# GpSimd clears the probabilities above the diagonal in the second attention, in place of mask products on TensorE

## The chip, the cores and the metric

The kernel runs on one core of a Trainium2 chip. The metric is the device time of one execution in microseconds, the median of several runs. The engines are TensorE (PE in the profile; its weight loads are PEld), VectorE (DVE), ScalarE (ACT), GpSimd (POOL) and SyncE (SP), each with its own queue in order, and they wait for each other through semaphores.

## What is computed

```python
x = x + attn_a(layernorm(x))      # causal attention with relative position bias
x = x + ffn(layernorm(x))         # 8 experts, top 2, and one shared
x = x + attn_b(layernorm(x))      # causal attention: the stage that changes
x = x + ffn(layernorm(x))

def attn_b(x):                    # x: (8, 512, 128), 16 heads of 8
    q, k, v = heads(x @ Wq + bq), heads(x @ Wk + bk), heads(x @ Wv + bv)
    scores = einsum('bhqd,bhkd->bhqk', q, k) * DH ** (-0.5)
    causal = tril(ones((t, t), dtype=bool))
    scores = where(causal, scores, -inf)
    ctx = einsum('bhqk,bhkd->bhqd', softmax(scores, axis=-1), v)
    return ctx @ Wp + bp
```

## The kernel before

Four stages follow each other: attention `a`, experts `f`, attention `m`, experts `g`. Both attentions are the function `attention`; names in a trace carry the stage's letter. `relative` is true in `a` and false in `m`, and `tables` is `RelativeTables` or `CausalTables` accordingly.

An attention goes through steps b = -2 to 8, written out in full, each with 16 heads h. In step b the heads of batch b have their probabilities made, while the rows of batch b+1 are searched for their maxima and q and k of batch b+2 are prepared. Per head:

- PE (`products`, L688 and L694) multiplies q and k twice. The column products (keys on partitions, only blocks on or below the diagonal, 1280 queries in all) go into three banks `col_ps`; the row products of the next batch go into three banks `row_ps`. Each bank is written again only when its reader is through with the head before: ACT for `col_ps` (`exp_done`), DVE for `row_ps` (`row_read`).
- After all of a head's products PE adds the masks (`add_bias`, L314): four products of the identity and `keymask`, one for each diagonal block of 128 x 128, which add -1e30 above the diagonal. Only then does `col_full` count up.
- ACT (`probabilities`, L806) takes exp of the three banks into `prob`, eight buffers for eight heads, fp32. The row maximum is already in the product, as extra rows of q.
- DVE (`maxima`, L930) adds `rowmask` to the row products and takes the maximum of each row.
- PE (`values`, L714) multiplies the probabilities of four heads by v, with a column of ones for the sums, 16 products. This stands after the products of heads 4, 8 and 12, and, for a batch's last group, after those of head 0 of the next step. It waits for `exp_done`.

Between heads PE also does one "use" of the single bank `work` (`SLOTS`): transposes and projections for x, q, k, v, the context and the gate, each read by ACT or DVE before the next.

POOL has no part in a head. Its step is written as one run: `normalise(m)` for batch m = b+2 (waits for DVE's `ln_mv`), `low_of_x(m)`, the four remainders of q and k (L565; ACT rounds them to bf16 in three parts, POOL subtracts), the output bias (L573), `normalise_rows(b-1)` for the gate (L606 to L615), and `rank(b-1)` (L630 to L635). In stage `m` the first steps also gather the experts' rows for the residual (`gather_rows`, L653, one indirect DMA for each block of 128 rows): 20 at the end of step -1, and in step 0 eight after `low_of_x` and 16 after the bias. DVE adds them (`mix`).

`prob` holds, for each head, the key blocks 0, 1, 3 and 2 one after the other, with as many queries each as lie on or below the diagonal; `PCOL` says where each begins, and its first 128 columns are the diagonal block.

## Time and profile before

| | us |
|---|---|
| median of 3 runs | 1512.77 (1510.51 to 1513.0) |
| profiled execution, its own time | 1505.37 |
| its span, first to last instruction | 1503.0 |
| busy in the span: PE, DVE, ACT, POOL | 1163.0, 1021.0, 832.9, 659.5 |
| mean granted TensorE clock | 0.886 |

Stage `m` lies between about 768 and 1210 us of the span, its steps with probabilities (0 to 7) between 816 and 1188. Steps 1 to 5 are alike, to a hundredth of a microsecond in places, since nothing in them depends on data. A busy time says how long an engine had instructions under way; what a step costs is read from who waits for whom. In an order of time, `xN` joins N instructions of one line, and the brackets give the idle time of the engine before the row and what ended it.

### The profile page before, as it was taken

Reading aid. Unit: us, or ns where it says so; the run is one execution under the profiler, and the core shown is the slowest. Engines: PE = TensorE matmul, PEld = TensorE weight load, DVE = VectorE, ACT = ScalarE, POOL = GpSimd, SP = SyncE. Lnnn points to the kernel's source line nnn. Section 1 sums busy time; section 2 is a strip of 40 time slices with the busy share of each in tenths; the row PEclk is TensorE's granted clock in tenths of the full one; section 3 lists DMA queues with packets and bytes.
Section 4 is the critical chain, followed back from the end, with each engine's and each line's share of the span. In section 5 each row is a group of like instructions: output and inputs, shape, how many; then the busy total and the mean of one; then the engine's idle time right before and its main releaser. Section 6 shows DMA issues by size and latency. Waiting matters only on the chain. (4 is left out here: it accounts for less than half of the span.)

```text
span 1503.0 us, 28124 instructions
## 1 busy us (share of the span) xinstructions
PE 1163.0 (77%) x9830; PEld 712.9 (47%) x9830; DVE 1021.0 (68%) x3410; ACT 832.9 (55%) x1652; POOL 659.5 (44%) x789
## 2 busy tenths in 40 slices
PE   1388998989884779979336788898898725999983
PEld 0134444444443657858212344444444323887862
DVE  5488888888614846747369778888974155676773
ACT  2127777766552756747222566677656314776861
POOL 3113456454113377720256644434511126773276
PEclk9999999999986889989755789999999755999996
DMA  4835545556003116886255324443320043888423
GB/s 122 138 65 139 138 127 147 137 135 152 33 16 114 41 43 207 242 169 202 76 112 117 94 52 89 103 103 82 84 44 24 8 154 52 248 260 209 154 65 93
DMA packets 120776, 172.44 MB, mean 115 GB/s; under 512 B 23350, under 2 KB 90486, under 8 KB 117366
## 3 DMA queue, kind: packets, MB, share of 16 engines
q1 hardware_dynamic: 109500, 149.40, 37.0%
q0 software_dynamic: 9984, 20.47, 7.7%
q8 instruction: 78, 1.28, 0.4%
q10 hardware_dynamic: 1152, 0.79, 0.3%
q14 instruction: 62, 0.51, 0.1%
HBM read 111.82 MB, written 58.77 MB: 114 GB/s over the span
## 5 line engine op out<-in xcount | busy, mean ns | idle before, releaser
L930 DVE CUSTOM_DVE_ANT_0 a_row_ps<-a_row_ps,a_rowbias 128x512 f32<-128x512 f32 (+3 forms) x512 | 233.8, 524 | 51.4 <-PE a_row_ps L694 33.1
L930 DVE CUSTOM_DVE_ANT_0 m_row_ps<-m_row_ps,m_rowmask 128x512 f32<-128x512 f32 (+3 forms) x512 | 233.8, 524 | 40.5 <-PE m_row_ps L694 40.2
L806 ACT ACTIVATE m_prob<-m_col_ps 128x512 f32<-128x512 f32 (+1 forms) x384 | 174.5, 529 | 93.0 <-PE m_col_ps L314 92.9
L806 ACT ACTIVATE a_prob<-a_col_ps 128x512 f32<-128x512 f32 (+1 forms) x384 | 174.5, 529 | 85.2 <-PE a_col_ps L269 85.0
L694 PE MATMUL a_row_ps<-a_ks,a_qs 64*128 64x512 bf16 (+3 forms) x512 | 126.0, 331 | 53.7 <-DVE a_rowmax L930 28.7
L694 PE MATMUL m_row_ps<-m_ks,m_qs 64*128 64x512 bf16 (+3 forms) x512 | 129.3, 337 | 46.0 <-DVE m_rowmax L930 27.0
L688 PE MATMUL m_col_ps<-m_qs,m_ks 64*128 64x512 bf16 (+3 forms) x512 | 119.8, 319 | 28.3 <-ACT m_prob L806 19.2
L1620 DVE TENSOR_TENSOR f_hl<-f_hid,f_hh 128x512 fp32r<-128x512 f32 x124 | 92.4, 769 | 66.1 <-ACT f_hh L1451 64.5
L688 PE MATMUL a_col_ps<-a_qs,a_ks 64*128 64x512 bf16 (+3 forms) x512 | 115.4, 313 | 22.6 <-ACT a_prob L806 14.3
L1620 DVE TENSOR_TENSOR g_hl<-g_hid,g_hh 128x512 fp32r<-128x512 f32 x124 | 83.4, 694 | 45.2 <-ACT g_hh L1451 43.3
L1250 POOL DMA_INDIRECT f_xg<-x_rows,f_index x92 | 90.7, 986 | 38.7 <-issue 26.8
L653 POOL DMA_INDIRECT m_yg<-y_rows,slotu x64 | 63.3, 989 | 100.7 <-POOLq L86 82.4
L1250 POOL DMA_INDIRECT g_xg<-x_rows,g_index x92 | 89.8, 976 | 34.6 <-issue 27.7
L1265 POOL DMA_INDIRECT g_room<-y_rows,slotu x64 | 62.2, 972 | 63.8 <-DMA y_rows<-g_yrow 44.6
L714 PE MATMUL m_out_ps<-m_prob,m_vaug 128*32 128x512 f32 (+3 forms) x1024 | 87.8, 489 | 1.3 <-ACT m_prob L806 1.3
L714 PE MATMUL a_out_ps<-a_prob,a_vaug 128*32 128x512 f32 (+3 forms) x1024 | 84.3, 473 | 1.3 <-ACT a_prob L806 1.3
L694 PEld LDWEIGHTS a_row_ps<-a_ks,a_qs 64*128 64x128 bf16 x512 | 39.7, 97 | 94.9 <-DVE a_rowmax L930 65.0
L694 PEld LDWEIGHTS m_row_ps<-m_ks,m_qs 64*128 64x128 bf16 x512 | 40.2, 98 | 90.8 <-DVE m_rowmax L930 68.1
L688 PEld LDWEIGHTS m_col_ps<-m_qs,m_ks 64*128 64x128 bf16 x512 | 39.7, 96 | 88.3 <-ACT m_prob L806 59.3
L688 PEld LDWEIGHTS a_col_ps<-a_qs,a_ks 64*128 64x128 bf16 x512 | 39.5, 95 | 79.7 <-ACT a_prob L806 50.8
L1469 ACT ACTIVATE f_hid<-f_hid_ps,f_bias 128x512 f32<-128x512 f32 x92 | 60.0, 690 | 25.1 <-DMA f_bias<-in_bias 16.4
L930 DVE DVE_READ_ACCUMULATOR2_ANT m_rowmax<- 128x1 f32 x512 | 72.2, 141 | 0.0
(399 smaller groups left out, 2948.9 us busy)
## 6 DMA issues: line engine op xcount, KB each, us to landing
f_w<-w_halves SPq DMA_DIRECT2D x46, 512.0 KB
g_w<-w_halves SPq DMA_DIRECT2D x46, 512.0 KB, 4.8
qk_parts<-a_qkp SPq DMA_DIRECT2D x96, 128.0 KB, 2.3
qk_parts<-m_qkp SPq DMA_DIRECT2D x96, 128.0 KB
w_halves<-a_pair SPq DMA_DIRECT2D x18, 512.0 KB, 3.4
a_qs<-qk_parts SPq DMA_DIRECT2D x16, 384.0 KB
a_ks<-qk_parts SPq DMA_DIRECT2D x16, 384.0 KB
m_qs<-qk_parts SPq DMA_DIRECT2D x16, 384.0 KB
```

Source lines behind the costliest of these rows:

```text
L653: nc.gpsimd.indirect_dma_start(out=yg[:, n % YG, r, k, :], out_offset=None, in_=yrows, in_offset=bass.IndirectOffsetOnAxis(ap=slotu[:, at: ...
L688: nc.tensor.matmul(col_ps[i][:, col:col + width], ks[mine, h, P * cblk:P * (cblk + 1)], qs[mine, h, P * cblk:P * cblk + width], start=(x = ...
L694: ins = nc.tensor.matmul(row_ps[i][:, rcol:rcol + rwidth], qs[other, h, P * rblk:P * (rblk + 1)], ks[other, h, 0:rwidth], start=True, stop ...
L714: ins = nc.tensor.matmul(out_ps[32 * t:32 * (t + 1), q0:SEQ], vaug[par][:, j, h, :], prob[h % NPB][:, pcol:pcol + SEQ - q0], start=(j == 0 ...
L806: nc.scalar.activation(prob[h % NPB][:, SEQ * i:SEQ * i + width], col_ps[i][:, 0:width], ACT.Exp).then_inc(s["exp_done"], 1)
L930: ins = nc.vector.tensor_tensor_reduce(row_ps[i][:, col:col + width], row_ps[i][:, col:col + width], bias, 1.0, MASK, ALU.add, ALU.max, ro ...
L1250: nc.gpsimd.indirect_dma_start(out=xg[i % XG][:, k, :], out_offset=None, in_=gate.rows, in_offset=bass.IndirectOffsetOnAxis(ap=index[:, n: ...
L1265: nc.gpsimd.indirect_dma_start(out=yg[:, b, r, k, :], out_offset=None, in_=yrows, in_offset=bass.IndirectOffsetOnAxis(ap=slotu[:, n:n + 1] ...
L1469: nc.scalar.activation(hid[k][:], hid_ps[k][:], ACT.Gelu, bias=bias_of(i)[:, k:k + 1]).then_inc(s["gelu_done"], 1)
L1620: nc.vector.tensor_tensor(hl[i % 2][:, k, :], hid[k][:], hh[i % 2][:, k, :].bitcast(F32), ALU.subtract).then_inc(s["h_split"], 1)
```

## The change

In stage `m` PE's four mask products per head are gone, and with them `keymask`; each bank's `col_full` counts up with the last column product into it. exp is taken of unmasked scores on and above the diagonal alike. POOL then sets the part above the diagonal of each of a head's four diagonal blocks to zero in `prob` with two `affine_select`, each over two blocks of 128 columns (`clear_corners`), once all three exps of the head are done, and counts up `cleared`. `values` waits for `cleared` of its four heads in place of `exp_done`. Stage `a` keeps its order and its waits.

POOL's other work of steps 0 to 8 is cut up and put between the heads' clears (`step_clearing`): `normalise` after head 2's, `low_of_x` (and in step 0 eight gathers) after head 4's, the remainders after heads 6, 7, 7 and 8, the bias (and in step 0 the 16 gathers) after head 9's, `normalise_rows` after head 10's, `rank` after head 15's. Since POOL's queue is in order, a head's clear waits for all that stands before it.

```diff
-    def add_bias(self, bank, col, h, width):
-        return self.nc.tensor.matmul(bank[:, col:col + P], self.identb[:], self.keymask[:], start=False, stop=True,
-                                     skip_group_check=True)
...
+            def clear_corners(b, h):
+
+                pool.wait_ge(s["exp_done"], b * (3 * H) + 3 * (h + 1))
+                tile = prob[h % NPB]
+                for at in (tile[:, 0:2 * SEQ].rearrange("p (n q) -> p n q", q=SEQ)[:, :, 0:P],
+                           tile[:, PCOL[3][0]:PCOL[3][0] + 2 * P].rearrange("p (n q) -> p n q", q=P)):
+                    ins = nc.gpsimd.affine_select(out=at, in_=at, compare_op=ALU.is_ge, fill=0.0, base=0,
+                                                  pattern=[[0, 2], [1, P]], channel_multiplier=-1)
+                ins.then_inc(s["cleared"], 1)
...
+            def step_clearing(b, like, base):
+                m, ahead = b + 2, b + 2 < NB
+                for h in range(H):
+                    if b < NB:
+                        clear_corners(b, h)
+                    if h == 2 and ahead:
+                        normalise(m)
+                    if h == 4 and ahead:
+                        low_of_x(m, number_of(like, base, "turn_x", 0))
+                        if b == 0:
+                            gather_rows(5, 0, 2)
+                    if h == 6 and ahead:
+                        remainder(m, 0, 0)
+                    if h == 7 and ahead:
+                        remainder(m, 1, 0)
+                        remainder(m, 0, 1)
+                    if h == 8 and ahead:
+                        remainder(m, 1, 1)
+                    if h == 9 and ahead:
+                        add_bias_o(m)
+                        if b == 0:
+                            for n in (6, 7):
+                                gather_rows(n, 0, 2)
+                    if h == 10 and b >= 1:
+                        normalise_rows(b - 1, None if b == 1 else earlier(like, base, "gate_turn", 0))
+                if b >= 1:
+                    rank(b - 1)
...
-                                             qs[mine, h, P * cblk:P * cblk + width], start=(x == 0), stop=False,
-                                             skip_group_check=True)
+                            ins = nc.tensor.matmul(col_ps[i][:, col:col + width], ks[mine, h, P * cblk:P * (cblk + 1)],
+                                                   qs[mine, h, P * cblk:P * cblk + width], start=(x == 0),
+                                                   stop=(not relative), skip_group_check=True)
+                            if not relative and x == len(COLBANKS[i]) - 1:
+                                ins.then_inc(s["col_full"], 1)
...
-                if has_cols:
+                if has_cols and relative:
...
-                pe.wait_ge(s["exp_done"], b * (3 * H) + 12 * (g + 1))
+                if relative:
+                    pe.wait_ge(s["exp_done"], b * (3 * H) + 12 * (g + 1))
+                else:
+                    pe.wait_ge(s["cleared"], b * H + 4 * (g + 1))
```

On POOL, in step 1, from the last remainder to the gate's rows, there stood before (`m_qk32_1` is the remainder of k, `m_gx` the gate's rows):

```order
L565 TENSOR_TENSOR m_qk32_1<-m_rest1,m_qkp1 128x512
L573 TENSOR_TENSOR resid<-resid,m_bias_o 128x128 x4
L606 TENSOR_SCALAR m_gvar<-m_gmeanvar 128x4
L608 TENSOR_TENSOR m_grstd<-m_gvar,half_power 128x4
L615 TENSOR_SCALAR m_gx<-resid,m_gmeanvar,m_grstd 128x128 x4
L630 TENSOR_TENSOR m_beats<-m_beats,gate_tri 128x256
```

Now the selects of heads 9, 10 and 11 (`m_prob1` to `m_prob3`, since eight buffers go round) stand between them:

```order
L595 TENSOR_TENSOR m_qk32_1<-m_rest1,m_qkp1 128x512
L588 AFFINE_SELECT m_prob1<-m_prob1 128x2x128
L588 AFFINE_SELECT m_prob1<-m_prob1 128x256
L601 TENSOR_TENSOR resid<-resid,m_bias_o 128x128 x4
L588 AFFINE_SELECT m_prob2<-m_prob2 128x2x128
L588 AFFINE_SELECT m_prob2<-m_prob2 128x256
L648 TENSOR_SCALAR m_gvar<-m_gmeanvar 128x4
L650 TENSOR_TENSOR m_grstd<-m_gvar,half_power 128x4
L657 TENSOR_SCALAR m_gx<-resid,m_gmeanvar,m_grstd 128x128 x4
L588 AFFINE_SELECT m_prob3<-m_prob3 128x2x128
L588 AFFINE_SELECT m_prob3<-m_prob3 128x256
```

The order of POOL's own work is the same; the clear of head 11 stands behind `normalise_rows`.

On POOL, in step 0, after `low_of_x`, before:

```order
L642 TENSOR_TENSOR m_xl<-m_xnT0,m_xh 128x512
L653 DMA m_yg<-y_rows,slotu 128x128 x8
L565 TENSOR_TENSOR m_rest0<-m_qk32_0,m_qkp0 128x512
L565 TENSOR_TENSOR m_rest1<-m_qk32_1,m_qkp1 128x512
L565 TENSOR_TENSOR m_qk32_0<-m_rest0,m_qkp0 128x512
L565 TENSOR_TENSOR m_qk32_1<-m_rest1,m_qkp1 128x512
L573 TENSOR_TENSOR resid<-resid,m_bias_o 128x128 x4
L653 DMA m_yg<-y_rows,slotu 128x128 x16
```

and now, from the last remainder of step 0 on (two heads' selects shown, the next ten follow):

```order
L595 TENSOR_TENSOR m_qk_1<-m_rest,m_qkp 128x512
L588 AFFINE_SELECT m_prob<-m_prob 128x2x128
L588 AFFINE_SELECT m_prob<-m_prob 128x256
L601 TENSOR_TENSOR resid<-resid,m_bias_o 128x128 x4
L695 DMA m_yg<-y_rows,slotu 128x128 x16
L588 AFFINE_SELECT m_prob<-m_prob 128x2x128
L588 AFFINE_SELECT m_prob<-m_prob 128x256
```

The 16 gathers stand behind head 9's clear and ahead of head 10's.

On PE, one head without values, of a steady step, before (column products L688, row products L694, masks L314, a use of `work` L745):

```order
L688 MATMUL m_col_ps<-m_qs,m_ks 128x512
L694 MATMUL m_row_ps<-m_ks,m_qs 128x512
L688 MATMUL m_col_ps<-m_qs,m_ks 128x384
L694 MATMUL m_row_ps<-m_ks,m_qs 128x384
L688 MATMUL m_col_ps<-m_qs,m_ks 128x128
L694 MATMUL m_row_ps<-m_ks,m_qs 128x128
L688 MATMUL m_col_ps<-m_qs,m_ks 128x256
L694 MATMUL m_row_ps<-m_ks,m_qs 128x256
L314 MATMUL m_col_ps<-m_keymask,identb 128x128 x4
L745 MATMUL m_work_ps<-identb,m_mparts 24x128 x4
```

and now, the end of the same head:

```order
L730 MATMUL m_col_ps<-m_qs,m_ks 128x128
L738 MATMUL m_row_ps<-m_ks,m_qs 128x128
L730 MATMUL m_col_ps<-m_qs,m_ks 128x256
L738 MATMUL m_row_ps<-m_ks,m_qs 128x256
L792 MATMUL m_work_ps<-identb,m_mparts 24x128 x4
```

Only the masks are gone; nothing else moves on PE.

## Rows read from the trace of the kernel before

**Rows 1.** Busy times by window, one steady step (columns in the first line).
```profile
core 0: us, PE busy (x) PEld busy (x) DVE busy (x) ACT busy (x) POOL busy (x), PEclk, DMA share, GB/s
928.40:972.40 44.00, 39.15 (x386) 20.18 (x386) 37.59 (x167) 31.17 (x67) 18.81 (x26) 1.00 0.39 88
```

**Rows 2.** Groups by line: busy us, mean ns | idle before, its releaser.
```profile
L806 ACT ACTIVATE m_prob<-m_col_ps 128x512 f32<-128x512 f32 (+1 forms) x384 | 174.5, 529 | 93.0 <-PE m_col_ps L314 92.9
...
L314 PE MATMUL m_col_ps<-m_keymask,identb 128*128 128x128 bf16 x512 | 54.6, 234 | 0.0
```

**Rows 3.** PE in order of time (start, us): value products, step 0 and a steady step.
```profile
828.85 2.92 PE L714 MATMUL m_out_ps<-m_prob,m_vaug 128*32 128x512 f32 x32
841.29 2.36 PE L714 MATMUL m_out_ps<-m_prob,m_vaug 128*32 128x512 f32 x32
861.10 3.85 PE L714 MATMUL m_out_ps<-m_prob,m_vaug 128*32 128x512 f32 x32
...
921.97 2.36 PE L714 MATMUL m_out_ps<-m_prob,m_vaug 128*32 128x512 f32 x32
932.54 2.36 PE L714 MATMUL m_out_ps<-m_prob,m_vaug 128*32 128x512 f32 x32
943.19 2.36 PE L714 MATMUL m_out_ps<-m_prob,m_vaug 128*32 128x512 f32 x32
955.63 2.36 PE L714 MATMUL m_out_ps<-m_prob,m_vaug 128*32 128x512 f32 x32
966.01 2.36 PE L714 MATMUL m_out_ps<-m_prob,m_vaug 128*32 128x512 f32 x32
```

**Rows 4.** DVE in order of time: the first maximum after V12.
```profile
958.94 0.70 DVE L930 CUSTOM_DVE_ANT_0 m_row_ps<-m_row_ps,m_rowmask 128x512 f32<-128x512 f32 x1 [2.11 <-PE m_row_ps L694]
```

**Rows 5.** PE in order of time: the masks ahead of V12.
```profile
955.30 0.40 PE L314 MATMUL m_col_ps<-m_keymask,identb 128*128 128x128 bf16 x4
```

**Rows 6.** POOL groups, each form apart: busy us, mean ns.
```profile
L615 POOL TENSOR_SCALAR m_gx<-resid,m_gmeanvar,m_grstd 128x128 f32<-128x128 f32 x32 | 25.0, 794 | 0.8
L660 POOL CAST a_pair<-a_pair 128x512 fp32r<-128x512 f32 x18 | 11.0, 609 | 73.2 <-DMA a_pair<-in_whole 73.2
...
L140 POOL TENSOR_SCALAR_AFFINE_SELECT ident<-ident 128x128 f32<-128x128 f32 x1 | 0.3, 287 | 0.2 <-POOL gate_tri L137 0.2
```

**Rows 7.** POOL in order of time, the steady step.
```profile
928.40 0.23 POOL L592 TENSOR_SCALAR m_var_eps<-m_meanvar 128x4 f32<-128x4 f32 x1 [5.92 <-DVE m_meanvar L888]
...
929.86 3.13 POOL L599 TENSOR_SCALAR m_xn<-resid,m_meanvar,m_rstd 128x128 f32<-128x128 f32 x4
...
947.80 1.16 POOL L565 TENSOR_TENSOR m_qk<-m_rest,m_qkp 128x512 f32<-128x512 f32 x1 [1.25 <-ACT m_qkp L859]
...
950.57 0.24 POOL L606 TENSOR_SCALAR m_gvar<-m_gmeanvar 128x4 f32<-128x4 f32 x1
...
952.04 3.13 POOL L615 TENSOR_SCALAR m_gx<-resid,m_gmeanvar,m_grstd 128x128 f32<-128x128 f32 x4
```

**Rows 8.** ACT in order of time: exps of heads 7 and 9.
```profile
941.23 1.36 ACT L806 ACTIVATE m_prob<-m_col_ps 128x512 f32<-128x512 f32 x3
...
947.63 1.35 ACT L806 ACTIVATE m_prob<-m_col_ps 128x512 f32<-128x512 f32 x3
```

**Rows 9.** POOL in order of time, step 0.
```profile
825.44 3.14 POOL L599 TENSOR_SCALAR m_xn<-resid,m_meanvar,m_rstd 128x128 f32<-128x128 f32 x4
833.54 1.27 POOL L642 TENSOR_TENSOR m_xl<-m_xnT,m_xh 128x512 fp32r<-128x512 f32 x1 [4.97 <-ACT m_xnT L823]
...
844.84 1.17 POOL L565 TENSOR_TENSOR m_rest<-m_qk,m_qkp 128x512 f32<-128x512 f32 x1
...
853.71 0.98 POOL L653 DMA_INDIRECT m_yg<-y_rows,slotu  x1
...
872.47 0.95 POOL L653 DMA_INDIRECT m_yg<-y_rows,slotu  x1 [0.30 <-issue]
```

**Rows 10.** Busy times by window in step 6 (columns as in rows 1).
```profile
1116.00:1120.00 4.00, 2.23 (x18) 0.91 (x17) 3.97 (x20) 2.27 (x6) 2.71 (x4) 1.00 0.05 14
1120.00:1124.00 4.00, 3.99 (x28) 1.43 (x32) 2.43 (x12) 1.99 (x5) 1.68 (x3) 0.57 0.01 4
```

26 lines of the change are left out of this document (16 added, 10 removed).

## Prediction

> **What bounds the kernel now.** Start with the windowed busy times of one step of the second attention [rows 1]. Between 928.40 and 972.40 us DVE is busy 37.59 of 44.00 us, PE 39.15 (its matmul ends are modelled and overlap), ACT 31.17 and POOL 18.81. No engine is full. The step is a game between PE and DVE: PE may be one head ahead of DVE, since each row bank must be read by DVE before PE writes the next head into it. Most heads go at DVE's pace. Four times per step PE also has the value products of four heads to do, and DVE runs dry: before head 13 DVE sat idle 2.11 us, waiting for PE's row product [rows 4]. All DVE idle time of the step is 44.00 - 37.59 = 6.4 us, so that is the most that a lighter PE can give per step.
>
> The second view is the list of value products, one row per group of four heads [rows 3]. I name a group by the head after whose products it stands: V4, V8 and V12 belong to heads 0 to 3, 4 to 7 and 8 to 11 of the step's batch, V0 to the last four heads of the batch before. In the steady step V0, V4, V8, V12 and the next V0 start at 921.97, 932.54, 943.19, 955.63 and 966.01: intervals of 10.57, 10.65, 12.44 and 10.38, together 44.04 us. These starts are where the change puts its new wait, so I work with intervals between them.
>
> The third view is POOL in order of time [rows 7]: it has time to spare, but it has it in the wrong pieces. Once its input is there it does the whole of `normalise` (928.40 to 929.86 + 3.13 = 932.99, 4.59 us; I count 4.60) or of `normalise_rows` (950.57 to 952.04 + 3.13 = 955.17, again 4.60 us) without a break. Today nobody on PE's path waits for POOL within such a block.
>
> **Removed.** 512 mask products of 234 ns, 54.6 us of PE, and ACT's wait for them, 92.9 us in 98 waits [rows 2]. What it is worth on the path is less. Ahead of V12 four masks take 955.63 - 955.30 = 0.33 us [rows 5, 3]; that head's row products were already paced by DVE, so only this one set lies on the path there. With PE one set (V12, V0) or two sets (V4, V8, where a head without a wait for DVE stands in between) on the path, 6 x 0.33 = 2.0 us per step is the most; V4's DVE gap is smaller than two sets, so 1.8 us. ACT's waits disappear too, but ACT waits because it is early. GpSimd also drops the memset and the select that made `keymask`, before the first head: nothing.
>
> **Added: the price of one clear.** No row shows a select over 256 columns of fp32. One over 128 columns took 287 ns, a one-input cast over 512 columns 609 ns [rows 6]. A line through both has 0.84 ns per column and 0.18 us fixed, so 0.40 us for 256 columns; two per head, 0.80 us. Bounds: two at the price of 128 columns 0.57 us, two at double that price 1.15 us per head. I take 0.80, as both rows are one-input operations like this one. 16 x 0.80 = 12.8 us on top of POOL's 18.81 is 31.6 of 44: POOL does not become full. What matters is where each clear stands in POOL's order. I add 0.1 us for a signal from engine to engine.
>
> **The new wait, interval by interval in a steady step.** PE now waits, ahead of each V, for the clear of the fourth head of its group. Behind this wait PE's queue holds everything: the values, one use of the work bank, and the next row product that DVE needs.
> V0 to V4: POOL starts `normalise` when DVE's statistics are there, 928.40 - 921.97 = 6.43 us after V0, which no mask shortens. Then 4.60 us of `normalise`, and only then head 3's clear: 6.43 + 4.60 + 0.80 + 0.10 = 11.93, against 10.57 today: +1.36 [rows 7, 3].
> V4 to V8: the last exp of head 7 ended at 941.23 + 1.36 = 942.59, 0.60 before V8 [rows 8]; now 0.90 must lie between them, +0.30, and without the masks exp comes about as much earlier. 0, within -0.1 and +0.35.
> V8 to V12: POOL's last remainder starts at 947.80, 4.61 us after V8. The remainder and `add_bias_o` last 950.57 - 947.80 = 2.77. Between them stands head 9's clear, which also waits for its exp (947.63 + 1.35 = 948.98, just as the remainder ends) [rows 8]: 0.90. Then head 10's clear 0.80, `normalise_rows` 4.60, head 11's clear 0.80, signal 0.10: 4.61 + 2.77 + 0.90 + 0.80 + 4.60 + 0.80 + 0.10 = 14.58, against 12.44: +2.14 [rows 7, 3].
> V12 to V0: POOL has only clears here, 0.80 for each head of some 2.3 us. No wait; one set of masks is gone, -0.33.
> Sum +3.17 per step, and there are five such steps (1 to 5): **+15.9 us**. With clears of 0.57 it is 1.13 + 0 + 1.45 - 0.33 = 2.25 per step, 11 us in all; with 1.15 it is 1.71 + 0.35 + 3.19 - 0.33 = 4.9, 25 us.
>
> **Step 0** has GpSimd's 24 gathers between its heads. POOL ends `normalise` at 825.44 + 3.14 = 828.58, then clears head 3: V4 at 829.48 instead of 828.85, +0.63 [rows 9, 3]. From `low_of_x` (833.54) to the first remainder (844.84) there are 11.30 us, eight gathers among them. The remainder now starts after clears of heads 5 and 6: 833.54 + 0.63 + 11.30 + 1.60 = 847.07; with 1.16 of its own and head 7's clear, V8 is at 849.1 instead of 841.29. As in the steady step, from V8 to the end of the bias is 4.61 + 2.77 + 0.90 = 8.3: the 16 gathers start at 857.4. They last 872.47 + 0.95 - 853.71 = 19.7 us and stand ahead of the clears of heads 10 and 11: 857.4 + 19.7 + 1.6 + 0.1 = 878.8 for V12, which stood at 861.10: +17.7, and -0.33 to the next V0: **+17.4 us**. Bounds 16 and 19. This is the one term that is nearly all waiting on work that the rows already show.
>
> **Steps 6 and 7** have no `normalise`, remainders or bias, but the block of `normalise_rows` between heads 10 and 11: +2.1 each at V12. Against it stand 1.8 us of masks in step 6, some 2.4 in step 7, where no row products pace PE, and the clear of the very last head ahead of the last V, +0.9. **+1 us**, within -3 and +4.
>
> **TensorE's clock.** After the stretch 1116 to 1120, in which PE was busy 2.23 of 4.00 us, the granted clock of the next 4 us was 0.57, a mix of 2.4 and 1.2 GHz [rows 10]. A V at full clock takes 2.36 us, the one at 861.10 took 3.85 [rows 3]: 1.49 more. The new wait ahead of V12 comes after heads at DVE's pace, which have lost their masks besides, so PE does less there than in that stretch. I count one slow V per steady step, 5 x 1.49 = **+7.4 us**; bounds 0 and two per step, 14.9.
> The Trainium skill ("TensorE: Matmul & The Clock Gate", Part 1) says that "the default state is throttled, and activity releases the throttle"; by that rule a lighter PE with longer waits is granted less, which speaks against this change even where the waits are short. If the rule were left aside, the sum below would be 34 instead of 42. The trace agrees [rows 10].
>
> **Sum.** 15.9 + 17.4 + 1 + 7.4 = 41.7 us. The profiled execution (1505.37, span 1503.0) would become 1547. It is 7.4 below the median of the timed runs, 1512.77, so I add the sum to the median: 1554 us. All else is as it was: the first attention keeps its own path, and both expert stages start when the attention ends.
>
> **Rivals.**
> (a) GpSimd keeps up: DVE's gaps and ACT's earlier exps swallow every new wait, and only the masks are gone. For it: POOL is busy 43% of the step, and each clear is short. Against it: the blocks of 4.60 and 19.7 us are in the order, ahead of clears that PE needs. It decides at V12: faster only if heads 10 and 11 are cleared before 955.3 in the steady step and before 861 in step 0. Then 6 x 1.8 + 2.4 + 1 = 14 us less: 1499.
> (b) The steady waits don't show but step 0 does: 1512.8 + 17, less 5 x 1.8 = 9 of masks, 1521. It needs clears that slip ahead of the blocks, that is, statistics that come later than I think.
> (c) A select costs like the tensor_scalar with two operands, 794 ns per 128 columns [rows 6]: 1.59 us for 256, 3.2 per head, 51 + 18.8 = 70 us per step: POOL becomes the bound, near 1700.
> (d) As forecast but no slow V: 1547; two per step: 1562. Both lie inside the range.
>
> **Chances.** Forecast with (d) 0.84 (clock as counted 0.45, not at all 0.2, twice 0.19), (a) 0.05, (b) 0.04, (c) 0.05, no change 0.02. Range: low end 11 + 16 - 3 + 0 = 24, 1537; high end 25 + 19 + 4 + 15 = 63, 1576. A measurement of this kernel can tell about 0.2% (3 us) from no change. Faster 0.05, same 0.03, slower 0.92.
>
> **What would show it.** Right: L314's products gone; 256 selects of about 400 ns; PE's value products with idle time before them, released by POOL's selects, some 14 us in step 0 ahead of V12, 1 to 2.5 us ahead of V4 and V12 later; V12's `normalise_rows` just before it; the steady step at 47 to 49 us; PE clock under 1 in the steady steps. Wrong: steady step under 44 us (a); selects over 0.6 us (c); values waiting for ACT rather than POOL; DVE's maxima slower than before beside the selects, which I cost at nothing.

## The result, and the profile after

| | before | changed |
|---|---|---|
| median, us | 1511.64 (1503.14 to 1513.0, 4 runs) | 1563.69 (1557.26 to 1566.26, 4 runs) |
| ratio, with its 95% interval | | 1.0348 [1.0317, 1.0379] |
| profiled execution, its span, us | 1505.37, 1503.0 | 1566.26, 1564.4 |
| mean granted TensorE clock | 0.886 | 0.852 |

The changed kernel is slower by 3.5%, 52 us. The forecast was 1554 us with a range of 1537 to 1576. (The kernel before has one timed run more here than the forecast started from, which takes its median from 1512.77 to 1511.64 us.)

The groups of the changed kernel's profile that answer to [rows 2] show the select's price and the new wait (busy us, mean ns of one | idle time before, its releaser):

```profile
L588 POOL TENSOR_SCALAR_AFFINE_SELECT m_prob<-m_prob 128x256 f32<-128x256 f32 x256 | 98.0, 408 | 142.7 <-ACT m_prob L853 141.2
L761 PE MATMUL m_out_ps<-m_prob,m_vaug 128*32 128x512 f32 (+3 forms) x1024 | 111.6, 594 | 44.5 <-POOL m_prob L588 44.5
```

The masks are gone, 256 selects of 408 ns stand on POOL, and PE's value products have 44.5 us of idle time before them that POOL ends. Where that time lies is told by PE in order of time, which answers to [rows 3]: the groups V4, V8, V12 and V0 of step 0, then the same of one steady step with its own V0 ahead (start, duration, [wait <- who ended it]):

```profile
835.72 3.83 PE L761 MATMUL m_out_ps<-m_prob,m_vaug 128*32 128x512 f32 x32 [2.10 <-POOL m_prob L588]
856.00 3.93 PE L761 MATMUL m_out_ps<-m_prob,m_vaug 128*32 128x512 f32 x32 [7.18 <-POOL m_prob L588]
886.89 3.85 PE L761 MATMUL m_out_ps<-m_prob,m_vaug 128*32 128x512 f32 x32 [14.53 <-POOL m_prob L588]
900.01 4.10 PE L761 MATMUL m_out_ps<-m_prob,m_vaug 128*32 128x512 f32 x32
...
1002.78 3.92 PE L761 MATMUL m_out_ps<-m_prob,m_vaug 128*32 128x512 f32 x32
1016.12 2.38 PE L761 MATMUL m_out_ps<-m_prob,m_vaug 128*32 128x512 f32 x32 [0.25 <-POOL m_prob L588]
1026.99 2.36 PE L761 MATMUL m_out_ps<-m_prob,m_vaug 128*32 128x512 f32 x32 [0.54 <-POOL m_prob L588]
1041.07 4.50 PE L761 MATMUL m_out_ps<-m_prob,m_vaug 128*32 128x512 f32 x32 [1.80 <-POOL m_prob L588]
1054.01 3.91 PE L761 MATMUL m_out_ps<-m_prob,m_vaug 128*32 128x512 f32 x32
```

Two things are to be read here. In step 0 the three waits add up to 23.8 us. In the steady step they add up to only 2.59 us, and yet the step takes 1054.01 - 1002.78 = 51.23 us in place of 44.04: the waits are the smaller part of what it lost. The durations tell of the other part: V12 takes 4.50 us where [rows 3] has 2.36, and both V0 take 3.9 where it has 2.36.

Busy times by window, one for each of the four intervals and one for the whole step, answer to [rows 1] (the third number from a row's end, 0.76 in the first, is the granted clock):

```profile
core 0: us, PE busy (x) PEld busy (x) DVE busy (x) ACT busy (x) POOL busy (x), PEclk, DMA share, GB/s
1002.78:1016.12 13.34, 11.53 (x82) 5.31 (x81) 9.86 (x45) 6.49 (x15) 9.18 (x18) 0.76 0.23 34
1016.12:1026.99 10.87, 9.20 (x79) 3.92 (x79) 9.84 (x46) 8.57 (x19) 5.47 (x10) 1.00 0.08 22
1026.99:1041.07 14.08, 9.97 (x84) 4.51 (x85) 11.30 (x48) 10.22 (x22) 12.47 (x22) 0.85 0.70 160
1041.07:1054.01 12.94, 11.75 (x81) 4.96 (x81) 6.76 (x29) 5.97 (x13) 3.70 (x10) 0.76 0.24 70
1002.78:1054.01 51.23, 42.45 (x324) 18.70 (x323) 37.76 (x167) 31.24 (x67) 30.83 (x59) 0.83 0.33 75
```

PE has 324 products in the step where it had some 388, and is busy longer, 42.45 us in place of 39.15, at a clock of 0.83 in place of 1.00. DVE has much the same work, 37.76 us against 37.59, and its idle time has risen from 6.4 to 13.5 us. The largest piece of that stands before the first maximum after V12, and answers to [rows 4], which had 2.11 us there:

```profile
1047.18 0.70 DVE L977 CUSTOM_DVE_ANT_0 m_row_ps<-m_row_ps,m_rowmask 128x512 f32<-128x512 f32 x1 [6.62 <-PE m_row_ps L738]
```

POOL in order of time answers to [rows 7]. The first row begins the block of `normalise` ahead of V4, 7.95 us after V0; the forecast had it at 6.43. Ahead of V12 the gate's rows (L648 to L657) go through in one piece, from 1035.68 to 1040.28, and head 11's select stands behind them:

```profile
1010.73 0.23 POOL L634 TENSOR_SCALAR m_var_eps<-m_meanvar 128x4 f32<-128x4 f32 x1
...
1034.94 0.77 POOL L588 TENSOR_SCALAR_AFFINE_SELECT m_prob<-m_prob 128x256 f32<-128x256 f32 x2
1035.68 0.23 POOL L648 TENSOR_SCALAR m_gvar<-m_gmeanvar 128x4 f32<-128x4 f32 x1
1035.99 1.05 POOL L650 TENSOR_TENSOR m_grstd<-m_gvar,half_power 128x4 f32<-128x4 f32 x1
1037.15 3.13 POOL L657 TENSOR_SCALAR m_gx<-resid,m_gmeanvar,m_grstd 128x128 f32<-128x128 f32 x4
1040.24 1.50 POOL L588 TENSOR_SCALAR_AFFINE_SELECT m_prob<-m_prob 128x256 f32<-128x256 f32 x4
```

**Where the 52 us are.** I compare stretches inside stage `m`, by the starts of the value products. From V4 of step 0 (835.72) to the last V0 (1248.80) there are 413.1 us, where the kernel before has 359.1 (828.85 to 1187.98): 54 us more. They divide like this:

| stretch | before | changed | more |
|---|---|---|---|
| V4 of step 0 to its V0 | 46.2 | 64.3 | 18.1 |
| the five steps 1 to 5 | 226.7 | 260.0 | 33.3 |
| steps 6 and 7 | 86.2 | 88.8 | 2.6 |

V4 of step 0 itself comes 1.3 us later after the start of the stage. The stage started 5.6 us later in the profiled execution, with nothing of the change ahead of it; this offset is one reason why the two profiled executions differ by 61 us and the medians by 52. Over all profiled executions below, the stage's first product on PE comes anywhere from 751.3 to 764.2 us, though no edit touches anything ahead of it. That is why what follows is read from stretches within the stage as well as from medians.

### The profile page after: what moved, and what is told of

The parts are those of the page before. It is cut to its first block and busy times, and to the rows that moved or that the text cites. A ratio compares the mean times of both kernels' runs of the same rounds, so it can differ in the third digit from the quotient of the medians.

```text
span 1564.4 us, 27353 instructions
## 1 busy us (share of the span) xinstructions
PE 1170.4 (75%) x9318; PEld 695.1 (44%) x9318; DVE 1022.3 (65%) x3410; ACT 833.0 (53%) x1652; POOL 757.2 (48%) x1043
## 5 line engine op out<-in xcount | busy, mean ns | idle before, releaser
L738 PE MATMUL m_row_ps<-m_ks,m_qs 64*128 64x512 bf16 (+3 forms) x512 | 136.5, 351 | 60.9 <-DVE m_rowmax L977 41.2
L588 POOL TENSOR_SCALAR_AFFINE_SELECT m_prob<-m_prob 128x256 f32<-128x256 f32 x256 | 98.0, 408 | 142.7 <-ACT m_prob L853 141.2
L761 PE MATMUL m_out_ps<-m_prob,m_vaug 128*32 128x512 f32 (+3 forms) x1024 | 111.6, 594 | 44.5 <-POOL m_prob L588 44.5
L730 PE MATMUL m_col_ps<-m_qs,m_ks 64*128 64x512 bf16 (+3 forms) x512 | 125.1, 331 | 13.1 <-ACT m_prob L853 5.7
L730 PE MATMUL a_col_ps<-a_qs,a_ks 64*128 64x512 bf16 (+3 forms) x512 | 115.7, 314 | 23.8 <-ACT a_prob L853 14.1
L1667 DVE TENSOR_TENSOR g_hl<-g_hid,g_hh 128x512 fp32r<-128x512 f32 x124 | 83.3, 693 | 45.6 <-ACT g_hh L1498 43.7
L1312 POOL DMA_INDIRECT g_room<-y_rows,slotu x64 | 62.3, 973 | 65.4 <-DMA y_rows<-g_yrow 46.2
L761 PEld LDWEIGHTS m_out_ps<-m_prob,m_vaug 128*32 128x32 f32 x1024 | 36.7, 140 | 118.0 <-issue 61.8
L859 ACT COPY m_osb<-m_out_ps 128x512 f32<-128x512 f32 x32 | 18.7, 585 | 118.6 <-PE m_out_ps L761 118.6
```

Of the source, the lines that this page charges most:

```text
L588: ins = nc.gpsimd.affine_select(out=at, in_=at, compare_op=ALU.is_ge, fill=0.0, base=0, pattern=[[0, 2], [1, P]], channel_multiplier=-1)
L730: ins = nc.tensor.matmul(col_ps[i][:, col:col + width], ks[mine, h, P * cblk:P * (cblk + 1)], qs[mine, h, P * cblk:P * cblk + width], star ...
L738: ins = nc.tensor.matmul(row_ps[i][:, rcol:rcol + rwidth], qs[other, h, P * rblk:P * (rblk + 1)], ks[other, h, 0:rwidth], start=True, stop ...
L761: ins = nc.tensor.matmul(out_ps[32 * t:32 * (t + 1), q0:SEQ], vaug[par][:, j, h, :], prob[h % NPB][:, pcol:pcol + SEQ - q0], start=(j == 0 ...
L859: nc.scalar.copy(osb[g % 2][:], out_ps[:]).then_inc(s["out_read"], 1)
L1312: nc.gpsimd.indirect_dma_start(out=yg[:, b, r, k, :], out_offset=None, in_=yrows, in_offset=bass.IndirectOffsetOnAxis(ap=slotu[:, n:n + 1] ...
```

## The experiments

Two questions were open. What does each of GpSimd's blocks cost, and does its place or its price cost it? And why does the clock fall: because of the new waits, because TensorE has less to do without its masks, or both? The expectations give the theories letters and say what each expects. In short, A says that TensorE waits behind GpSimd's uncut blocks and that each wait brings a spell of low clock behind it, B that the lighter TensorE loses the clock without any wait, C that work given back to TensorE brings it back, D that the waits bring it down whatever else TensorE does.

The last three columns are read from the starts of the value products, as above. Ratios are to the kernel before on the same chip; medians of different groups of runs come from different chips. Three of the kernels leave the causal mask out of the second attention, wholly or for the most part, and so do not compute the reference: masks out, no selects; short selects; and masks out, idle products.

| kernel | median us | ratio [95%] | step 0 | steps 1 to 5 | steps 6, 7 |
|---|---|---|---|---|---|
| before | 1511.64 | 1 | 46.2 | 226.7 | 86.2 |
| changed | 1563.69 | 1.0348 [1.0317, 1.0379] | 64.3 | 260.0 | 88.8 |
| changed, again | 1565.34 | 1.0331 [1.0303, 1.0358] | 64.1 | 259.9 | 88.9 |
| masks out, no selects | 1515.42 | 1.0024 [0.9994, 1.0055] | 45.4 | 240.6 | 79.8 |
| gathers spread | 1550.44 | 1.0224 [1.0191, 1.0256] | 47.1 | 258.8 | 88.7 |
| blocks cut | 1544.73 | 1.0193 [1.0157, 1.0229] | 64.9 | 241.9 | 86.7 |
| masks kept beside the selects | 1569.89 | 1.0401 [1.0344, 1.0459] | 66.9 | 257.3 | 93.7 |
| short selects | 1550.81 | 1.0280 [1.0220, 1.0339] | 63.3 | 247.8 | 87.7 |
| spread and cut | 1519.95 | 1.0056 [1.0030, 1.0083] | 45.6 | 236.2 | 86.7 |
| masks out, idle products | 1485.05 | 0.9835 [0.9784, 0.9886] | 43.7 | 216.9 | 75.9 |
| spread, cut, idle products | 1503.27 | 0.9968 [0.9948, 0.9988] | 48.0 | 218.5 | 82.4 |
| changed, idle products | 1560.20 | 1.0343 [1.0303, 1.0384] | 66.5 | 254.9 | 87.4 |
| changed, products in the wait | 1561.66 | 1.0361 [1.0320, 1.0402] | 65.7 | 252.4 | 89.4 |
| before, idle products | 1497.93 | 0.9923 [0.9896, 0.9951] | 44.5 | 222.0 | 82.9 |

### The changed kernel again

Without an edit, on the chip of the three that follow.

> The changed kernel once more, beside the others of this group. Theory A (PE waits behind POOL's uncut blocks, and each wait is followed by a spell at 1.2 GHz) and theory B (the lighter PE alone loses its clock, waits matter little) both expect 1555 to 1567 us, with a steady step of 51.2 us; a steady step that differs by more than 0.3 us would mean that the length of 51.2 hangs on something that changes from run to run.

Measured: 1565.34 us (1562.64 to 1571.22), ratio 1.0331 [1.0303, 1.0358]. The steady step from 1008.99 to 1060.20 takes 51.21 us, to 0.02 us that of the first profile. The pattern of the step is fixed, and tenths of a microsecond in it can be read.

### Masks out, and no selects

```diff
                     if b < NB:
-                        clear_corners(b, h)
...
-                if relative:
-                    pe.wait_ge(s["exp_done"], b * (3 * H) + 12 * (g + 1))
-                else:
-                    pe.wait_ge(s["cleared"], b * H + 4 * (g + 1))
+                pe.wait_ge(s["exp_done"], b * (3 * H) + 12 * (g + 1))
```

> Mask products removed, no selects at all, values wait for exp again (the part above the diagonal is left in, so the causal mask is missing from the second attention's probabilities). This is what the lighter PE is worth alone. Theory A: no V waits for POOL, steady step 42.2 us (44.04 less 1.8), full clock in it, whole kernel 12 to 16 us faster than the kernel before. Theory B: the clock falls in the steady steps even without waits (mean under 0.9 there), steady step 44 us or more, kernel no faster than before.

Measured: 1515.42 us, ratio 1.0024 [0.9994, 1.0055]. 512 products less on PE, no wait for POOL, and no gain that can be measured. PE in order of time over one steady step of this kernel, and its window:

```profile
1018.17 4.49 PE L756 MATMUL m_out_ps<-m_prob,m_vaug 128*32 128x512 f32 x32
1031.12 3.25 PE L756 MATMUL m_out_ps<-m_prob,m_vaug 128*32 128x512 f32 x32
1042.24 2.36 PE L756 MATMUL m_out_ps<-m_prob,m_vaug 128*32 128x512 f32 x32
1054.61 3.45 PE L756 MATMUL m_out_ps<-m_prob,m_vaug 128*32 128x512 f32 x32
```

```profile
1018.17:1065.92 47.75, 41.47 (x323) 17.59 (x322) 37.58 (x167) 31.15 (x67) 18.90 (x26) 0.86 0.37 81
```

No value group waits, but three of four are longer than 2.36 us and the step takes 47.75 us, 3.7 more than with the masks. B's own forecast holds: taking work from an engine that waits for another made its clock fall. What the masks cost on the path is hidden behind that: the five steps 1 to 5 are some 14 us longer than before, and the steps 6 and 7 are 6.4 shorter.

### The gathers of step 0, spread

```diff
-                        if b == 0:
-                            gather_rows(5, 0, 2)
...
-                        if b == 0:
-                            for n in (6, 7):
-                                gather_rows(n, 0, 2)
...
+                    if b == 0:
+                        for j in GATHER_AT.get(h, ()):
+                            gather_one(*j)
...
+            GATHER_AT = {0: GATHERS[0:2], 1: GATHERS[2:4], 3: GATHERS[4:5], 4: GATHERS[5:6], 5: GATHERS[6:8], 8: GATHERS[8:9],
+                         9: GATHERS[9:10], 10: GATHERS[10:12], 11: GATHERS[12:14], 12: GATHERS[14:16], 13: GATHERS[16:18],
+                         14: GATHERS[18:21], 15: GATHERS[21:24]}
```

> The changed kernel, but the 24 gathers of step 0 stand one to three at a time between its heads instead of 8 and 16 in a row. Theory A: V12 of step 0 no longer waits 14.5 us nor V8 7.2 us; 17 to 24 us less than the changed kernel, about 1541 us; the steady step stays at 51.2. Theory B, or any in which that wait covered later work (DVE's additions of the gathered rows, loads of q and k): under 5 us.

Measured: 1550.44 us, 15 less than the changed kernel on the same chip. V8 and V12 of step 0 in it:

```profile
854.71 4.05 PE L770 MATMUL m_out_ps<-m_prob,m_vaug 128*32 128x512 f32 x32 [0.75 <-POOL m_prob L588]
872.89 3.65 PE L770 MATMUL m_out_ps<-m_prob,m_vaug 128*32 128x512 f32 x32
```

The waits of 7.18 and 14.53 us have become 0.75 and none, and step 0 falls from 64.1 to 47.1 us. It still issues the same 24 gathers. So nearly all of what step 0 had lost was the place of the gathers; what is left is 47.1 us against 46.2 before. I had expected 17 to 24 us less for the whole kernel; the median fell by 15, step 0 by 17. The steady steps stay as they were, 258.8 us for five.

### The blocks of row operations, cut in two

`normalise` is issued in two pieces with a head's clear between them, `normalise_rows` in three, and the bias goes from head 9 to head 12. So this run moves the bias as well as cutting the blocks.

```diff
+                    if h == 3 and ahead:
+                        normalise_cut(m, 0)
                     if b < NB:
                         clear_corners(b, h)
-                    if h == 2 and ahead:
-                        normalise(m)
+                    if h == 3 and ahead:
+                        normalise_cut(m, 1)
...
-                    if h == 9 and ahead:
+                    if h == 12 and ahead:
                         add_bias_o(m)
...
+                    if h == 9 and b >= 1:
+                        rows_cut(b - 1, turned, 0)
                     if h == 10 and b >= 1:
-                        normalise_rows(b - 1, None if b == 1 else earlier(like, base, "gate_turn", 0))
+                        rows_cut(b - 1, turned, 1)
+                    if h == 11 and b >= 1:
+                        rows_cut(b - 1, turned, 2)
```

> The changed kernel, but normalise is cut in two around head 3's clear, normalise_rows in three behind the clears of heads 9, 10 and 11, and the output bias moved behind head 12's; the gathers as in the changed kernel. POOL does the same work. Theory A: waits ahead of V4 and V12 shrink from 0.25 and 1.80 us to under 0.3, V12 runs at full clock, steady step 43 to 46 us, 25 to 40 us less than the changed kernel; step 0 keeps its wait. Theory B: the PE is as light as before, so the slow V's stay and the step is 49 us or more.

Measured: 1544.73 us, 21 less than the changed kernel on the same chip. The steady step takes 47.79 us, and one wait of 0.55 us is left in it. Three of its value groups:

```profile
1040.27 4.49 PE L798 MATMUL m_out_ps<-m_prob,m_vaug 128*32 128x512 f32 x32
...
1065.03 2.36 PE L798 MATMUL m_out_ps<-m_prob,m_vaug 128*32 128x512 f32 x32 [0.55 <-POOL m_prob L588]
1076.65 3.54 PE L798 MATMUL m_out_ps<-m_prob,m_vaug 128*32 128x512 f32 x32
```

It is the step of the kernel without masks and selects, to 0.04 us: 47.79 against 47.75. With its blocks cut and the bias moved, GpSimd's clearing costs nothing more in a steady step. Neither theory had this: A gave 43 to 46 us a step at full clock and 25 to 40 us less for the kernel, B 49 us or more. The blocks cost something, and the low clock stays without their waits. The two waits of step 0 stay (7.20 and 13.83 us).

### The masks kept beside the selects

PE's mask products of the kernel before are back, `col_full` counts up behind them again, and GpSimd clears as well.

```diff
+    def add_bias(self, bank, col, h, width):
+        return self.nc.tensor.matmul(bank[:, col:col + P], self.identb[:], self.keymask[:], start=False, stop=True,
+                                     skip_group_check=True)
...
-                if has_cols and relative:
+                if has_cols:
```

> The changed kernel with the mask products of before left in as well: selects, waits and POOL's order as in the changed kernel, PE as busy as before. Theory C (masks out only gave a steady step of 47.7 us with V's at 1.2 GHz: the clock falls because the PE is lighter, and the waits add their own length only): full clock in the steady steps, step 44.04 + 1.4 + 0.3 + 2.1 = 47.8 us, less than the 51.2 of the changed kernel though PE does more. Theory D (the waits by themselves bring the clock down too): V12 and V0 stay slow, step 50 to 52 us.

Measured: 1569.89 us, ratio 1.0401 [1.0344, 1.0459]. V12 of the steady step, and two windows ahead of it (the select's line is L595 here):

```profile
1043.19 4.31 PE L766 MATMUL m_out_ps<-m_prob,m_vaug 128*32 128x512 f32 x32 [1.26 <-POOL m_prob L595]
```

```profile
1037.00:1039.00 2.00, 1.18 (x11) 0.50 (x11) 2.00 (x9) 0.00 (x0) 1.92 (x5) 1.00 0.68 147
1039.00:1041.00 2.00, 1.78 (x16) 0.69 (x13) 2.00 (x10) 1.80 (x4) 1.90 (x4) 0.84 1.15 213
```

The masks don't hold the clock once GpSimd's blocks stand where the change put them: the step takes 51.37 us with them. So B isn't the whole story: the clock falls with light heads and no waits, and it falls with the masks in and waits. I took this for D. But the rows say less than D does: the clock was already falling in 1039 to 1041, and the wait began at 1043.19 - 1.26 = 1041.93.

### Short selects

```diff
-                for at in (tile[:, 0:2 * SEQ].rearrange("p (n q) -> p n q", q=SEQ)[:, :, 0:P],
-                           tile[:, PCOL[3][0]:PCOL[3][0] + 2 * P].rearrange("p (n q) -> p n q", q=P)):
+                for at in (tile[:, 0:2 * SEQ].rearrange("p (n q) -> p n q", q=SEQ)[:, :, 0:8],
+                           tile[:, PCOL[3][0]:PCOL[3][0] + 2 * P].rearrange("p (n q) -> p n q", q=P)[:, :, 0:8]):
                     ins = nc.gpsimd.affine_select(out=at, in_=at, compare_op=ALU.is_ge, fill=0.0, base=0,
-                                                  pattern=[[0, 2], [1, P]], channel_multiplier=-1)
+                                                  pattern=[[0, 2], [1, 8]], channel_multiplier=-1)
```

> The changed kernel with selects over 16 columns in place of 256 (most of the part above the diagonal is left in, so the causal mask is mostly missing): same places and waits, POOL's price of a clear some 0.3 us instead of 0.77. If the place behind the blocks is what costs, the waits ahead of V4 and V12 shrink by only one and three times 0.45 us: steady step 49 to 50 us, 6 to 12 us less than the changed kernel. If the price of the selects is what costs: step 47.7 us as with masks out only, 25 us less or more.

Measured: 1550.81 us, ratio 1.0280 [1.0220, 1.0339]. Against the changed kernel, which ran in another group of runs (1565.34 us, ratio 1.0331), that is 14 us less by the medians and 8 by the ratios. The select's group, V12 of step 0 and V12 of a steady step:

```profile
L588 POOL TENSOR_SCALAR_AFFINE_SELECT m_prob<-m_prob 128x16 f32<-128x16 f32 x256 | 45.7, 203 | 169.4 <-ACT m_prob L853 167.9
```

```profile
883.73 4.50 PE L761 MATMUL m_out_ps<-m_prob,m_vaug 128*32 128x512 f32 x32 [13.25 <-POOL m_prob L588]
...
1080.45 3.98 PE L761 MATMUL m_out_ps<-m_prob,m_vaug 128*32 128x512 f32 x32 [1.56 <-POOL m_prob L588]
```

A select costs 203 ns for 16 columns and 408 for 256: 0.85 ns a column and 0.19 us fixed. A clear at half its price still leaves 1.56 of 1.80 us at V12, and 13.25 of 14.53 in step 0. Place, not price, makes those waits. The price is not nothing, though. The gain of 6 to 12 us that I gave lies between these two figures, and within the stage it is in the steps 1 to 5 (247.8 in place of 259.9 us, 2.4 a step): where whole blocks stand, a clear's own length counts too.

### Spread and cut together

> Gathers spread and POOL's blocks cut, together. If the two costs are apart, their gains add: 15 + 20 us less than the changed kernel, about 1530 us, steady step 47.8 us as with the blocks cut alone, and V's at 1.2 GHz remain, since the PE is as light. Anything near the kernel before, 1514, would speak against the theory that the light PE costs 3.6 us per step.

Measured: 1519.95 us, ratio 1.0056 [1.0030, 1.0083], 10 us less than the 1530 of the two gains added. The steps 1 to 5 take 236.2 us, 5.7 less than with the blocks cut alone, as two of them take 45.4 and 45.1 us, at a clock of 0.91 and 0.92. Of the 3.3% that the changed kernel loses, 2.75 are gone with POOL's order alone. The later steady steps are again those of the kernel without masks and selects:

```profile
1019.21:1066.87 47.66, 41.41 (x323) 17.67 (x323) 37.15 (x167) 31.28 (x67) 31.03 (x59) 0.86 0.37 81
```

These steps have the clock of 0.86 of that kernel, and what is left against the kernel before goes with it, as the version with idle products below shows.

### Masks out, with idle products

The kernel without masks and selects, and 18 products a step that nobody reads: two in each of nine heads in which PE waits for DVE. The next product into the bank overwrites them. The 512 columns of `rowmask` are multiplied by the identity; PE waits once, at its start, for `rowmask` to be made (not shown).

```diff
+                            if not relative and i == 0 and has_rows and h in (2, 3, 6, 7, 10, 11, 12, 14, 15):
+                                for _ in range(2):
+                                    nc.tensor.matmul(col_ps[0][:, 0:SEQ], identb[:], tables.rowmask[:], start=True, stop=True,
+                                                     skip_group_check=True)
                             ins = nc.tensor.matmul(col_ps[i][:, col:col + width], ks[mine, h, P * cblk:P * (cblk + 1)],
```

> As masks out only (no masks, no selects, the part above the diagonal left in), but PE does idle products of 128x512 whose result is overwritten: two ahead of the first column product of heads 2, 3, 6, 7, 10, 11, 12, 14 and 15, where PE waits for DVE anyway; 9216 columns per step against 8192 of the masks. Theory C: the clock is back to 1.00 in the steady steps and the step is 42.2 to 43.5 us instead of 47.7, the kernel 25 us or more under masks out only, about 1490 to 1500. If something else than activity made the V's slow (ACT's earlier exps, DVE's reads): 47.7 stays.

Measured: 1485.05 us, ratio 0.9835 [0.9784, 0.9886], 30 us below the same kernel without them by the medians, 28 by the ratios, and more than the 1490 to 1500 us that C gave. The steady step:

```profile
961.17:1003.82 42.65, 37.95 (x342) 17.92 (x341) 37.65 (x167) 31.17 (x67) 18.81 (x27) 1.00 0.40 91
```

PE does 18 products more than without them (342 against 323 in the records of the two windows) and is busy 37.95 us in place of 41.47. C holds: the clock is 1.00, all four value groups of this step take 2.36 us, and the step falls by 5.1 us, from 47.75 to 42.65.

### Spread, cut and idle products: a version against the kernel before

> A candidate for the best version: the changed kernel with its selects, the gathers of step 0 spread one or two between heads and the blocks of four row operations cut in two (1520 us without more), and with 18 idle 128x512 products a step, overwritten in PSUM at once, in the heads in which TensorE waits for VectorE's maxima. Where these products held the clock without masks and selects, the kernel fell from 1515 to 1485 us, that is by 30 us over seven steps, 4.3 a step. If the clock is what stands between this version and the one before (theory C), a steady step comes from 47.7 to about 43 to 44 us and the kernel to 1488 to 1500 us, ahead of both. If the clears' waits that are left bring the clock down by themselves (theory D), the steps stay at 46 to 47.7 and the kernel at 1508 to 1520.

Measured: 1503.27 us (1498.62 to 1510.03, 12 runs), ratio 0.9968 [0.9948, 0.9988]. The steady step has full clock and two short waits, 0.36 and 0.54 us:

```profile
974.88:1017.84 42.96, 37.59 (x337) 17.88 (x340) 37.34 (x167) 31.27 (x67) 30.90 (x59) 1.00 0.40 90
```

GpSimd can clear the corners in a version that is ahead of the kernel before, by 0.3%. It is less than C gave, 1488 to 1500. The steady steps came out as expected, 43 to 44 us, but the start to subtract from was wrong: spread and cut, the kernel had two steps of 45.4 and 45.1 us, where I reckoned with 47.7 in all. And step 0 takes 48.0 us here, 2.5 more than without the idle products. Nor is the 0.3% the clears' own: the idle products alone, on the kernel before, give 0.8% (below).

### The changed kernel with idle products, and with products in the wait

The first is the diff of the idle products above on the changed kernel. The second issues eight such products into the value products' bank, ahead of the wait for heads 8 to 11. For that it also moves every group's wait for that bank (`out_read`) ahead of the wait for the clears (not shown):

```diff
+                    if g == 2 and b >= 1:
+                        for _ in range(8):
+                            nc.tensor.matmul(out_ps[:, 0:SEQ], identb[:], tables.rowmask[:], start=True, stop=True,
+                                             skip_group_check=True)
                     pe.wait_ge(s["cleared"], b * H + 4 * (g + 1))
```

> The changed kernel with nothing else than the 18 idle 128x512 products a step in the heads in which TensorE waits for VectorE's maxima; GpSimd's work stands where the change put it. Theory D (the wait of 1.8 us before the fourth value group of a step brings the clock down whatever TensorE did before): that group keeps 4.5 us of duration in place of 2.4, only the first group of a step is quick again (2.4 in place of 3.9), a step takes 48.5 to 50 us and the kernel 1540 to 1555. Theory C (light work before the wait is what counts): all groups at 2.4 us, a step at about 47, which is what the waits cost alone, and the kernel at 1530 to 1540.

> The changed kernel with 8 idle 128x512 products into the bank of the value products, which the first of them overwrites, issued before the wait for the clears of heads 8 to 11, from step 1 on: TensorE works through most of the 1.8 us in which it stood idle. Theory D (the idle wait brings the clock down): the group behind it takes 2.4 us in place of 4.5 and the two after it gain, 2 to 4 us a step of 51.2, and the kernel comes to 1540 to 1552 us. Theory C (the light work of the heads before it): the group stays at 4.5 us, the products themselves run at the lower clock and add 0 to 1.5 us a step, 1564 to 1575 us.

Measured: 1560.20 us, ratio 1.0343 [1.0303, 1.0384], and 1561.66, ratio 1.0361 [1.0320, 1.0402]. Both are the changed kernel's time within their intervals (1.0331 and 1.0348), and both lie outside what either theory gave: the first was to take 1530 to 1555 us, the second 1540 to 1552 or 1564 to 1575. The first kernel, V12 and V0:

```profile
993.03 2.36 PE L765 MATMUL m_out_ps<-m_prob,m_vaug 128*32 128x512 f32 x32 [1.96 <-POOL m_prob L588]
1003.26 4.49 PE L765 MATMUL m_out_ps<-m_prob,m_vaug 128*32 128x512 f32 x32
```

Right behind a wait of 1.96 us stands a V12 at full clock, and the V0 behind it, which waited for nothing, is the slow one. In the other steps 1 to 5 of this kernel V12 takes 3.72 to 4.00. D as I had put it, the wait itself brings the clock down for the group behind it, is wrong. In the second kernel the wait ahead of V12 is gone, since the idle products stand in it, but they run at half clock themselves, as the clock had fallen ahead of them:

```profile
1087.00:1088.00 1.00, 0.74 (x8) 0.41 (x5) 1.00 (x4) 0.86 (x2) 0.90 (x2) 0.71 0.91 188
1088.00:1089.00 1.00, 1.00 (x6) 0.21 (x4) 1.00 (x7) 0.58 (x2) 1.00 (x2) 0.50 1.31 270
```

V12 of the same step, behind the idle products:

```profile
1093.39 2.77 PE L764 MATMUL m_out_ps<-m_prob,m_vaug 128*32 128x512 f32 x32
```

So one part of D did come: with the wait filled, V12 takes 2.36 to 2.77 us in the steps 1 to 5 in place of 4.50. But the idle products take 3.2 us where the wait took 1.80, and the V0 behind is as slow as before, 3.5 to 4.3 us. By stretches the steps 1 to 5 are 7.5 us shorter than the changed kernel's in this kernel and 5.0 in the first; the timed ratios don't show it.

### When the clock falls

The first profile shows the same at a finer grain. Here is the changed kernel by windows of 2 us up to V12; its wait began at 1041.07 - 1.80 = 1039.27:

```profile
1034.00:1036.00 2.00, 0.72 (x4) 0.13 (x3) 1.97 (x9) 0.97 (x3) 1.92 (x7) 1.00 0.51 152
1036.00:1038.00 2.00, 1.65 (x12) 0.73 (x12) 2.00 (x7) 1.22 (x3) 1.90 (x3) 0.68 1.19 229
1038.00:1040.00 2.00, 1.27 (x8) 0.23 (x5) 2.00 (x11) 1.57 (x4) 2.00 (x3) 0.50 0.95 135
```

And the kernel before at the same place:

```profile
995.00:997.00 2.00, 1.00 (x8) 0.33 (x9) 2.00 (x9) 0.00 (x0) 1.90 (x3) 1.00 0.65 166
997.00:999.00 2.00, 1.76 (x16) 0.79 (x15) 2.00 (x10) 1.75 (x4) 2.00 (x3) 1.00 1.14 197
```

The clock had gone from 2.4 to 1.2 GHz (1.00 to 0.50) by 1038, before the wait began, after a stretch in which PE was busy 0.72 of 2.00 us and DVE set the pace. The kernel before is busy 1.00 of 2.00 in the same heads, and keeps the full clock. So the wait ahead of V12 isn't what brings the clock down; it is down when the wait begins. It may keep it down for longer: by windows of 1 us the clock is low from 1036.7 to 1046.9 here, 10.2 us, and from 1087.4 to 1094.3, 6.9 us, where idle products fill the wait. That light heads are enough to bring it down is what the kernel without masks and selects shows, which has no waits for POOL. It is no matter of one short stretch's busy share alone: with the masks kept beside the selects, PE was busy 1.18 of 2.00 us and the clock fell all the same.

### The kernel before with idle products

> The kernel before, masks on TensorE, with the same 18 idle 128x512 products a step. It tells what of the best version's 6 us comes from the idle products alone. Its steady steps have the full clock already, so there is nothing for the products to give back there; they can only gain in steps 0 and 6 (value groups of 3.7 us), at most some 5 us, and they cost TensorE some of its lead. If the clock given back is all that the best version has over the kernel before, this one comes to 1500 to 1505 us as well. If what it has over it is the lighter TensorE at the full clock (steady step 42.96 against 44.04 us, five times), this one stays at 1507 to 1520 us, with a steady step of 44.0 us or somewhat more.

Measured: 1497.93 us (1492.98 to 1502.72, 6 runs), ratio 0.9923 [0.9896, 0.9951]. I expected 1507 to 1520 and at most some 5 us of gain; it gained 11. It is the fastest kernel here that computes the whole reference. A steady step:

```profile
919.84:963.69 43.85, 40.06 (x402) 20.69 (x405) 37.39 (x168) 31.30 (x67) 18.94 (x27) 1.00 0.39 89
```

That step is the old one, to 0.2 us. The gain lies in the steps of the kernel before that were not steady. Its steps 1, 4 and 5 took 46.9, 45.4 and 46.3 us and take 44.6, 43.8 and 44.5 now, while step 3 goes from 44.0 to 45.2; in all steps 1 to 5 give 4.8 us, steps 6 and 7 another 3.3, step 0 another 1.7. I had counted only steps 0 and 6.

## Why the prediction was right, and where it was wrong

The time, 1563.69 us, is 10 above the 1554 forecast and inside the range. The sum of the parts was 41.7 us; the medians differ by 52, the ratio's interval gives 48 to 57. By the prediction's own steps:

**The price of a clear: right.** 0.80 us per head was taken, from a line through two rows; the rows show two selects in 0.76 to 0.77 us. The whole 256 take 98.0 us, 2 x 408 ns a head.

**Step 0: the mechanism right, 2 us too small.** +17.4 was worked out, with bounds 16 and 19; measured +19.4 (18.1 from V4 on, 1.3 ahead of it), a little over the upper one. V12 waits 14.53 us for selects that stand behind 16 gathers, and spreading the gathers took 17 us of the step away. V4 came 1.3 us later and not 0.63, and V12 another 18.9 (51.2 us behind V4 in place of 32.3) and not 17.1.

**Steps 6 and 7: near enough.** +1, within -3 and +4; measured +2.6.

**The waits of a steady step: right, where they can be seen apart from the clock.** The forecast without the clock was 47.21 us a step: 44.04, less 1.8 for the masks, plus 5.0 for the two blocks and the clears. No whole step of the changed kernel has the full clock, but with idle products it has all four intervals at full clock or near it, three in one step and V4 to V8 in the next:

```profile
954.35:966.47 12.12, 9.04 (x85) 4.70 (x85) 10.69 (x49) 7.20 (x16) 9.69 (x20) 1.00 0.32 51
1017.63:1028.48 10.85, 9.40 (x82) 4.03 (x83) 9.27 (x43) 8.02 (x17) 5.37 (x10) 1.00 0.09 23
978.95:993.03 14.08, 10.24 (x89) 4.62 (x90) 11.36 (x48) 10.23 (x22) 12.47 (x22) 1.00 0.65 154
993.03:1003.26 10.23, 9.37 (x84) 4.38 (x85) 6.82 (x29) 5.89 (x13) 3.40 (x9) 0.91 0.35 89
```

They add up to 47.28 us; as a price of the step at full clock this is an estimate, put together from two steps. Against the 42.65 us of the kernel without masks and selects at full clock, the blocks and the clears cost 4.6 us, where 5.0 was forecast. That miss and the one in the masks (44.04 - 42.65 = 1.4 for 1.8) cancel. The waits ahead of V4 and V12 are 1.91 and 1.96 us there, in the 1 to 2.5 given. In the changed kernel itself only 0.25 is left ahead of V4. The slow V0 makes both sides late: DVE's statistics are ready 7.85 us after V0, `normalise` starts at 7.95 in place of 6.43, and PE arrives hardly before the clear. A short wait in the trace doesn't mean that the block costs little. Cutting the blocks and moving the bias took the step from 51.2 to 47.8 us, 3.4; that is their price at the low clock.

**What the masks are worth: right, but not to be had by taking them away.** Up to 1.8 us a step and 14 in all was the estimate. At full clock on both sides, the kernels with idle products, with and without masks, take 43.85 and 42.65 us a step, 1.2 apart, and their ratios, 0.9923 and 0.9835, differ by 13 us, as do the stretches within the stage. Without the idle products, taking away the masks gave a ratio of 1.0024 [0.9994, 1.0055], no gain.

**The clock: this is the step that failed.** The prediction said "I count one slow V per steady step, 5 x 1.49". It named both the "new wait ahead of V12" and heads that "have lost their masks besides", but priced only one V at half clock, the one behind the wait. In size: a steady step takes 51.2 us where the estimate at full clock is 47.3, so the clock costs 3.9 us a step and not 1.49. In the kernel without masks and selects it costs 47.75 - 42.65 = 5.1 us, by two kernels that differ in the idle products alone. It is more than a slow V, because everything that PE does near it is slow too, and DVE starves (6.62 us idle behind V12). In cause: the clock falls before that wait begins, and without masks it falls with no wait at all. The case with two slow V, at 1562 us and a chance of 0.19, is the one whose pattern came, V12 at 4.50 and V0 at 3.9 us. That its 1562 is so near to 1563.69 is in part luck: its terms add up to 49 us, and the stretches in the traces (19.4, 33.3 and 2.6) to 55.

A steady step then adds up in two ways. In the order masks, blocks, clock: 44.04 - 1.4 + 4.6 + 3.9 = 51.1. In the order masks, clock, blocks: 44.04 - 1.4 + 5.1 + 3.4 = 51.1. Measured is 51.2. They agree if the clock and the blocks overlap by 1.2 us: the price of either depends on whether the other is there. For the five steps the forecast had 15.9 + 7.4 = 23.3 us; it was 33.3. The clock has 5 x (3.9 - 1.49) = 12 us of the difference, and the changed kernel's fifth step, at 54.8 us, another 3.6. Against them stands that the prediction took all five steps of the kernel before at 44.04 us, while they take 46.9, 44.0, 44.0, 45.4 and 46.3, 6.5 us more in all. Forecast and measured by interval, in us:

| interval | before | forecast without clock | at full clock, idle products | changed |
|---|---|---|---|---|
| V0 to V4 | 10.57 | 11.93 | 12.12 | 13.34 |
| V4 to V8 | 10.65 | 10.65 | 10.85 | 10.87 |
| V8 to V12 | 12.44 | 14.58 | 14.08 | 14.08 |
| V12 to V0 | 10.38 | 10.05 | 10.23 | 12.94 |

The excess of the changed kernel stands in the two intervals that begin with a slow V. V8 to V12, which GpSimd's block ends, takes 14.08 us at either clock.

The rule of the Trainium skill ("TensorE: Matmul & The Clock Gate", Part 1), that the default state is throttled and activity releases the throttle, agrees with the two kernels without masks: 0.86 in the steady step without idle products, 1.00 with them. The prediction has the lighter PE beside this rule, but its 7.4 us are priced by the wait alone.

**The rivals.** (a) fell with its condition: heads 10 and 11 were not cleared in time. Its time, 1499, was near what a cut and spread order together with a held clock gives, 1503. (b) and (c) fell with the steady step and the select's price. What would have shown the forecast wrong, DVE's maxima slower beside the selects, did not come: 37.76 us of DVE work a step against 37.59.

**What stays open.** With GpSimd's blocks whole, neither the masks (51.4 us a step) nor the idle products (51.15) gave the step back; only one of the five steps with idle products, at a mean clock of 0.95, took 48.9. In the others waits and clock trade places: the interval V12 to V0 fell from 12.94 to 11.84, and V0 to V4 rose from 13.34 to 14.37, with a wait of 1.81 ahead of V4. Why the clock falls there in spite of the idle products, and why it falls ahead of V12 in the kernel that has both masks and whole blocks, isn't shown; the heads there stand at other distances than before, and that is all that the rows tell. Nor is it settled which is better, the version with GpSimd's clears or the kernel before with idle products. Both ran on the same chip, in different groups of runs: 1503.27 and 1497.93 us, ratios 0.9968 [0.9948, 0.9988] and 0.9923 [0.9896, 0.9951], which meet at their ends. By stretches within the stage the first is 3.4 us ahead in steps 1 to 5, 0.5 ahead in steps 6 and 7 and 3.6 behind in step 0, so about level; but its stage starts 6.7 us later in the profiled execution, with nothing of the edits ahead of it.

## What to carry to other kernels

Before work is taken off TensorE in a stretch where another engine sets the pace, ask what the clock does: 64 fewer small products a step took a steady step from 44.0 to 47.75 us, more than the masks had cost there. A few products into a bank that is overwritten anyway, placed where TensorE waits for the engine that sets the pace, are a cheap test of how much time the clock holds. Here they gained 11 us without any of the change, and nothing as long as GpSimd's whole blocks were on the path. When an engine takes on work that another one waits for, look at the longest block in its queue, and not at its busy share: GpSimd was busy 60 to 72% of a step in the versions with whole selects, and its order alone moved the kernel by 42 us (1.0331 to 1.0056). Price a wait and a low clock together where they meet: each hides a part of the other.

## What the runs showed of the hardware that I had not expected

- The granted clock fell from 1.00 to 0.50 after PE had been busy 0.72 of 2.00 us, and it did not with 1.00 of 2.00 in the same heads of the kernel before. Yet it fell with 1.18 of 2.00 where masks and waits came together. The step without masks took 47.75 us at 0.86 and 42.65 at 1.00, the latter with 18 products more.
- An idle wait of 1.96 us was followed by value products at full clock (2.36 us), and a wait of 1.80 by products at half (4.50). In both the clock stood where it was when the wait began. With products in the wait the group behind it took 2.36 to 2.77 us.
- A select on GpSimd over fp32 costs 0.19 us and 0.85 ns a column, by 203 ns for 16 and 408 for 256 columns. VectorE's work in a step took 37.76 us beside the selects and 37.59 before.
